# A graph-attention layer and a two-hop convolution: two reorderings on GpSimd and VectorE

### What does this kernel compute?

```python
h = relu(layernorm(x))
x = x + gat(h)        # attention over the in-edges and a self loop, + h @ W_res, then gamma * layernorm(...) + beta
h = relu(layernorm(x))
z = gcn(gcn(h, W1, b1), W2, b2)   # each: scale by 1/sqrt(degree), sum over in-edges and a self loop
x = x + where(z >= 0, z, prelu_a * z)
```

### Which lines change?

In the dense stage GpSimd's order within a slot becomes tags, zs, adds, powers (before: adds, zs, tags, powers), and VectorE makes the second shift nb1 at the start of its slot, ahead of the products with gamma (before: behind them). In the attention stage GpSimd makes y's power ahead of the second source gather (before: behind that gather and the third node gather), and VectorE makes y's shift behind the second of the four sums and the first half's normalisation (before: ahead of all four). No operation is added or dropped.

```diff
@@ dense, VectorE, step @@
+                    if runs(i, 4, G):
+                        g, c = i - 4, (b - 4) % U
+                        dve.wait_ge(r1_ready, g + 1)
+                        after(dve, n1_ready, g - 1)
+                        nc.vector.scalar_tensor_tensor(nb1[c % 2][:], mv1[c % 2][:, :, 0], -1.0, r1[c % 2][:],
+                                                       ALU.mult, ALU.mult).then_inc(nb1_ready, 1)
                     if runs(i, 3, G):
...
                             nc.vector.tensor_tensor(y, y, gamma_d[:].unsqueeze(1).broadcast_to([P, HT, D]), ALU.mult
                                                     ).then_inc(yg_ready, 1)
-                    if runs(i, 4, G):
...
-                        nc.vector.scalar_tensor_tensor(nb1[c % 2][:], mv1[c % 2][:, :, 0], -1.0, r1[c % 2][:],
-                                                       ALU.mult, ALU.mult).then_inc(nb1_ready, 1)
@@ dense, GpSimd, step @@
+                    tag_step(i)
+                    if runs(i, 5, G):
+                        g, c = i - 5, (b - 5) % U
+                        for m in range(K):
...
+                            nc.gpsimd.tensor_scalar(zs[:, m, :, :], zp[c % 2][:, m, :, :], am_col[:, m:m + 1],
+                                                    abz_col[:, m:m + 1], ALU.mult, ALU.add).then_inc(zs_ready, 1)
                     if runs(i, 0, G):
...
                         last.then_inc(xb_ready, 1)
-                    if runs(i, 5, G):
...
-                    tag_step(i)
                     if runs(i, 3, G):
@@ attention, GpSimd, step @@
                             gather_node(i, b, 1)
-                            gather_source(i, q, 1)
-                            gather_node(i, b, 2)
                         if runs(i, 3, S + 1):
...
                             nc.gpsimd.tensor_tensor(ry[r][:], vy[r][:], neg_half[:, 0:Q], ALU.pow).then_inc(ry_ready, 1)
                         if runs(i, 0, S):
+                            gather_source(i, q, 1)
+                            gather_node(i, b, 2)
                             gather_source(i, q, 2)
@@ attention, VectorE, step @@
-                        if runs(i, 3, S + 1):
...
                         for c in range(Q):
...
                                 if c % 2 == 1:
                                     normalise(i - 2, (b - 2) % 2, c // 2)
+                            if c == 1 and runs(i, 3, S + 1):
+                                g, q = i - 3, (b - 3) % 2
+                                dve.wait_ge(ry_ready, g + 1)
+                                after(dve, yn_ready, g - 1)
+                                nc.vector.scalar_tensor_tensor(nby[q][:], mvy[q][:, :, 0], -1.0, ry[q][:], ALU.mult, ALU.mult
+                                                               ).then_inc(nby_ready, 1)
```

More of the change, by code:

```diff
@@ L544, in step @@
                                                     ).then_inc(yg_ready, 1)
-                    if runs(i, 4, G):
-                        g, c = i - 4, (b - 4) % U
-                        dve.wait_ge(r1_ready, g + 1)
-                        after(dve, n1_ready, g - 1)
-                        nc.vector.scalar_tensor_tensor(nb1[c % 2][:], mv1[c % 2][:, :, 0], -1.0, r1[c % 2][:],
-                                                       ALU.mult, ALU.mult).then_inc(nb1_ready, 1)
                     if runs(i, 3, G):
@@ L651, in step @@
                 def step(i, b):
+                    tag_step(i)
+                    if runs(i, 5, G):
+                        g, c = i - 5, (b - 5) % U
+                        for m in range(K):
+                            pool.wait_ge(zp_ready, K * g + m + 1)
+                            after(pool, zt_ready, K * (g - 1) + m + 1)
+                            passed(pool)
+                            nc.gpsimd.tensor_scalar(zs[:, m, :, :], zp[c % 2][:, m, :, :], am_col[:, m:m + 1],
+                                                    abz_col[:, m:m + 1], ALU.mult, ALU.add).then_inc(zs_ready, 1)
                     if runs(i, 0, G):
```

### Where does the old version spend its time?

The page is one execution under the profiler, slowest core; times in us unless marked ns, Lnnn a source line. Parts: engine busy times, 40 slices in busy tenths (PEclk is TensorE's granted clock), DMA queues, the critical chain, the costliest instruction groups (busy, mean ns, idle before and its releaser), DMA issues. The chain is left out here.

```text
span 3986.8 us, 65819 instructions
## 1 busy us (share of the span) xinstructions
PE 3126.0 (78%) x14210; PEld 2277.9 (57%) x14210; DVE 3309.3 (83%) x9459; ACT 2422.5 (61%) x6300; POOL 3043.0 (76%) x3463
## 2 busy tenths in 40 slices
PE   3999999999999999999995888888888300177777
PEld 2666666666666666666663766676666300144444
DVE  5999999999999999999996677777777655577776
ACT  2888888888888888888884445544445433211111
POOL 4999998999999999899994555555555377677777
PEclk9999999999999999999997867777777655587887
DMA  3767766677766767666673555445554388777775
GB/s 116 251 244 253 248 248 246 243 254 247 251 250 248 253 245 254 239 249 251 245 254 130 158 164 165 160 160 169 167 167 162 134 281 292 242 254 243 249 242 191
DMA packets 243906, 878.81 MB, mean 220 GB/s; under 512 B 51561, under 2 KB 55499, under 8 KB 218712
## 3 DMA queue, kind: packets, MB, share of 16 engines
q1 hardware_dynamic: 177592, 726.01, 51.2%
q0 software_dynamic: 66208, 151.80, 12.4%
HBM read 312.76 MB, written 568.62 MB: 221 GB/s over the span
## 5 line engine op out<-in xcount | busy, mean ns | idle before, releaser
L805 PE MATMUL ps_y<-w_ya,h0t 128*128 128x256 f32 x3136 | 715.8, 382 | 3.1 <-DVE ps_y L567 3.1
L781 PE MATMUL ps_z<-h1t,w 128*128 128x512 f32 x1568 | 705.4, 592 | 0.0
L805 PEld LDWEIGHTS ps_y<-w_ya,h0t 128*128 128x128 f32 x3136 | 584.6, 191 | 76.5 <-DVE ps_y L567 3.3
L710 ACT ACTIVATE n<-x,nb,r 128x256 f32<-128x256 f32 x784 | 406.6, 589 | 280.2 <-DVE nb L549 280.2
L658 POOL TENSOR_TENSOR nd<-xg,beta_b 128x512 f32<-128x512 f32 x392 | 490.6, 1273 | 46.5 <-DMA xg<-in_x 46.5
L1064 POOL DMA_INDIRECT ndg<-nodes,index x197 | 196.0, 995 | 372.2 <-DVE x1e L1285 279.8
L781 PEld LDWEIGHTS ps_z<-h1t,w 128*128 128x128 f32 x1568 | 282.6, 190 | 281.2 <-issue 281.2
L731 ACT ACTIVATE nd<-xg,nb,r 128x256 f32<-128x256 f32 x784 | 405.4, 592 | 36.5 <-DVE nb L572 36.5
L632 POOL TENSOR_TENSOR r<-ve,neg_half 128x4 f32<-128x4 f32 x392 | 402.4, 1027 | 30.7
L561 DVE SCALAR_TENSOR_TENSOR x<-ps_y,ry,nd 128x256 f32<-128x256 f32 x784 | 340.4, 476 | 23.1 <-POOL ry L632 23.1
L760 PEld LDWEIGHTS ps_td<-ident,n 128*128 128x128 f32 x1568 | 169.3, 141 | 315.9 <-issue 301.5
(11 more groups left out here) (298 smaller groups left out, 7587.2 us busy)
## 6 DMA issues: line engine op xcount, KB each, us to landing
nodes<-nd SPq DMA_DIRECT2D x196, 1024.0 KB, 4.0
xg<-in_x SPq DMA_DIRECT2D x196, 512.0 KB, 6.3
rows<-n SPq DMA_DIRECT2D x196, 512.0 KB, 4.8
out_x<-og SPq DMA_DIRECT2D x196, 512.0 KB, 6.5
partial<-acc SPq DMA_DIRECT2D x49, 544.0 KB
x_slots<-x1e SPq DMA_DIRECT2D x49, 512.0 KB
rows<-n1e SPq DMA_DIRECT2D x49, 512.0 KB, 5.5
h1own<-rows SPq DMA_DIRECT2D x49, 512.0 KB, 5.7
```

Source lines behind the costliest of these rows:

```text
L710: last = nc.scalar.activation(n1[c][:, t, 0:D], x1[c][:, t, :], ACT.Relu, bias=nb1[c % 2][:, t:t + 1], scale=r1[c % 2][:, t:t + 1])
L781: last = nc.tensor.matmul(ps_z[m][:], w_12[:, k, m * P:(m + 1) * P], h1t[c % 2][:, k, :, :].rearrange("p t n -> p (t n)"), start=k == 0, s ...
L805: last = nc.tensor.matmul(o, h0t[c % 2][:, h * HT + t, k, :], w_sum[:, k, :], start=False, stop=t == HT - 1 and k == K - 1, skip_group_che ...
```

### How long did it take before?

| | before |
|---|---|
| median of 3 runs | 3991.32 us |
| the profiled execution, time | 3988.49 us |
| its span | 3986.8 us |
| VectorE busy | 3309.3 us (83%) |
| TensorE busy | 3126.0 us (78%) |
| GpSimd busy | 3043.0 us (76%) |
| ScalarE busy | 2422.5 us (61%) |

### What happened to the run time?

The kernel now needs 2.9% less time.

| | before | after |
|---|---|---|
| median | 3996.35 us (4 runs, 3990.14 to 4001.64) | 3874.03 us (4 runs, 3863.94 to 3901.6) |
| ratio | 1 | 0.9705, 95% interval 0.9651 to 0.976 |
| the profiled execution: time, span | 3988.49, 3986.8 us | 3879.07, 3877.3 us |
| first softmax of the attention stage (end of the dense part) | 2202.1 us | 2165.5 us |
| first to last softmax of that stage | 917.5 us | 842.1 us |

A fourth run before the change lifts that median from 3991.32 to 3996.35 us. The kernel is faster by 122 us in the medians and by 109.5 us between the two profiled executions. Those 109.5 us are 36.6 us ahead of the attention stage and 75.4 us in it, less 2.5 us behind it.

The account below looks back on a forecast made before the run. The prediction took GpSimd and VectorE in lockstep to bound the dense stage, and the loop from softmax through sums to logits the attention stage. 3991 - 30 (dense) - 40 (attention) = 3921 us, range 3880 to 3972.

Parts of the forecast that it names:

- Dense, GpSimd's order: Dense stage: moving the adds frees VectorE about 1 us per slot; GpSimd alone sets about 10.37 us; gain 30 us.
- Dense, the second shift: Dense stage: the earlier nb1 serves ScalarE, which waits 275.3 us but does not set the slot; worth nothing more.
- The strongest way to the other side: Dense stage: moments held until adds end, r1 0.5 us late per slot, costs about 100 us, 4050 us; slower 0.07.
- Attention, the wait: Attention stage: VectorE's 53.5 us wait in 17 slots at y's shift, on the softmax-sums-logits loop, goes away.
- Attention, its price: Attention stage: gain is TensorE's 39.5 us wait for the sums, no more, since TensorE's clock decides what follows.
- Which of the two attention moves: Attention stage: power about 2.5 us earlier and shift about 3 us later together remove the wait; no separate sizes.

### Why the forecast had the waits right and one price too small

The forecast was 3921 us (3880 to 3972), from 30 us in the dense stage and 40 us in the attention stage; 3874.03 us were measured, 6 us below its range.

- **Dense, GpSimd's order: right.** The forecast said that GpSimd waits 0.19 us per slot for VectorE's moments, because the adds hold up VectorE's tiny first shift for about 1 us, and that without this GpSimd alone sets a slot of 10.37 us. Measured: the shift went from 1.06 to 0.15 us in the mean, the slot to 10.37 us, the attention stage starts 36.6 us sooner (30 forecast). With GpSimd's order changed alone it starts 34.8 us sooner. This is the stall that the Trainium skill describes in "SBUF — State Buffer", section "SBUF: two separate sides": GpSimd and a VectorE operation with two SBUF inputs share a port pair that one of them holds exclusively. The trace agrees for the adds; beside GpSimd's powers the same kind of VectorE operation took 0.15 us all the same, and there the measurement decides.
- **Dense, the second shift: right.** It was forecast to be worth nothing, though ScalarE waited 275.3 us for it. Alone it took 3999.81 us, ratio 1.0011 (1.0001 to 1.0021). ScalarE's wait was slack.
- **The strongest way to the other side: did not come.** It was that VectorE's moments, which now run beside GpSimd's adds, might be held up until the adds end. The first of them takes the 0.17 us that it took before.
- **Attention, the wait: right in kind.** VectorE stood 53.5 us at y's shift, on the loop from softmax through sums to TensorE's next logits. The change took the wait away, and the sixteen slots of 22 us with it.
- **Attention, its price: the step that failed.** The forecast counted TensorE's 39.5 us of waiting for the sums "and no more, since TensorE's clock decides what follows": any change of that clock was put at nothing, without a reason. The stage gave 75.4 us, and its mean granted clock rose from 0.75 to 0.80. A reckoning by slot classes, which no run checks, splits this: about 41 us are the wait itself (16 slots of 22.0 us became slots like the 19.4 us ones, at about the same clock: 16 x 2.6 us), and about 28 us come from eight more slots at the short length (8 x 3.4 us, 19.4 to 16.0), which all have a granted clock of 0.88 or more, the longer ones 0.70 or less. The clock does decide what follows, but it is not given from outside: it follows TensorE's idle time. Filling most of TensorE's remaining idle time in the changed kernel with 14 needless matmuls per slot shows it: the stage's clock rose from 0.80 to 1.00, and the kernel went from 3874.03 to 3803.67 us. With the same filling but y's wait kept as before the change, the clock was 0.87 and the stage 133.9 us longer. The Trainium skill says the same in kind ("TensorE: Matmul & The Clock Gate", Part 1: a monitor of TensorE's activity sets its clock). Without the filling the link is less direct: before the change the clock fell behind TensorE's waits for ScalarE's copies, which the change left in place, and in all but one slot the wait for the sums began after the fall. By what steps its removal led to eight more slots at the high clock stays open.
- **Which of the two attention moves: not foreseen.** The forecast took them as one remedy. With the shift alone moved behind the first half's sum the kernel took 3898.43 us and the stage 833.2 us; with the power alone made sooner 3950.92 us and 872.2 us; with both 842.1 us. The shift's move alone brings all of the stage's gain.

So the main cause of the gain is VectorE's shift for y moved off the path from softmax to the first half's sum: by itself 3898.43 us against 3994.53, ratio 0.9752 (0.9719 to 0.9785). GpSimd's dense order is the second: by itself 3956.37 us, 0.99 (0.9868 to 0.9932).

What stays open beside that: the last few microseconds between the parts. After the change the four runs spread from 3863.94 us (mean granted clock over the execution 0.882) to 3901.6 us (0.868), in step with the clock. Whether the sooner power costs the 9 us that separate 842.1 from 833.2 us, or the order in which short and long slots happened to follow, one trace of each can't tell.

### What carries over to other kernels?

Put a small operation that waits on a slow engine behind the large ones that the next stage waits for, not ahead of them: being asked for 3 us later did more than being made 2.5 us sooner. Where the granted clock in the profile is below 1.00, expect that a wait which leaves TensorE idle can be worth more than its length (here 75.4 us for 39.5), and look at the clock slot by slot: the mean of 0.75 was a cycle of 0.65, 0.68 and 0.92. Look up which idle time stands ahead of each fall, too: here it was another wait than the one that the change took away, and filling it gave 72.8 us more. An engine pair in lockstep, both over 90% busy, is limited by the one whose waits vanish when the other is sped up; a tiny operation that takes far longer than its twin names the collision.

### What did the runs show of the hardware?

- TensorE's granted clock in the attention stage followed its idle time closely enough that adding work sped the kernel up: 3.39 us of matmuls more in each slot, and the stage went from 842.1 to 769.3 us at a clock of 1.00. In the dense stage it is 1.00 before and after (200 to 2000 us).
- The clock came and went in a cycle of three slots: before the change a short slot (16.4 us, granted clock 0.92) was followed by the one in which VectorE stood at the shift (22.0 us, 0.65), then by one of 19.6 us (0.68), and so on for most of the stage. Its falls came behind idle times as short as 1.5 us: 1.00 from 2606 to 2608 us, 0.63 in the next 2 us, 0.50 after that, behind a wait of 1.46 us for ScalarE's copies that ended at 2606.71.
- Not every GpSimd operation with two inputs in SBUF holds VectorE up: the first shift was held until the adds' end (1.16 us), while the second shift took 0.15 us (801.41 to 801.56) in the midst of a power that lasted from 801.30 to 802.31. In 54 slots of the dense stage it lay wholly within a power, and took 0.15 us each time.
